# A graph layer's residual add: the x rows join the selection in PSUM by an identity product on TensorE, and VectorE closes a group with one operation instead of two

## What was changed

`t_win` and the semaphore `fin_done` go. In `select`, between the first and the second of the four products, PE multiplies the 42 `x` rows by a 42 x 42 identity and accumulates them into the first 128 columns of the same PSUM rows. DVE's `finish` keeps its first operation, which now writes `res`; the second is dropped. `select` and `select_again` wait for `res_done` where they waited for `fin_done`, and PE waits for the `x` rows where DVE did.

```diff
+            def add_x(g):
+                pe.wait_ge(xw_in[g % AHEAD], 16 * (g // AHEAD + 1))
+                pe.matmul(sel_ps[g % 2][0:WN, 0:F], ident[0:WN, 0:WN], x_win[:, g % AHEAD, :], start=False, stop=False)
+
             def select(g):
                 pe.wait_ge(S_["st_evac"], g + 1)
                 pe.wait_ge(S_["L_done"], g + 1)
-                wait(pe, "fin_done", g - 1)
+                wait(pe, "res_done", g - 1)
                 for t in range(GT):
+                    if t == 1:
+                        add_x(g)
                     i = pe.matmul(sel_ps[g % 2][0:WN, 0:F + 1], L[:, g % 2, t, :], ST[:, g % 2, t, :],
...
-                wait(pe, "fin_done", g)
+                wait(pe, "res_done", g)
...
             def finish(g):
                 k = g % 2
                 dve.wait_ge(S_["sel_done"], g + 1)
-                dve.wait_ge(xw_in[g % AHEAD], 16 * (g // AHEAD + 1))
-                dve.scalar_tensor_tensor(t_win[:, k, :], b2_rows[0:WN, :], sel_ps[k][0:WN, F:F + 1], sel_ps[k][0:WN, 0:F],
-                                         ALU.mult, ALU.add).then_inc(S_["fin_done"], 1)
-                dve.wait_ge(S_["fin_done"], g + 1)
                 wait(dve, "out_stored", 16 * (g - RS + 1))
-                dve.tensor_tensor(res[:, g % RS, :], t_win[:, k, :], x_win[:, g % AHEAD, :], ALU.add).then_inc(S_["res_done"], 1)
+                dve.scalar_tensor_tensor(res[:, g % RS, :], b2_rows[0:WN, :], sel_ps[k][0:WN, F:F + 1], sel_ps[k][0:WN, 0:F],
+                                         ALU.mult, ALU.add).then_inc(S_["res_done"], 1)
```

More of the change, by code:

```diff
@@ L141, in gnn_kernel @@
         ST = sb("ST", [P, 2, GT, F + 1], f32)
-        t_win = sb("t_win", [WN, 2, F], f32)
         res = sb("res", [WN, RS, F], f32)
@@ L160, in gnn_kernel @@
             rel_T rel_col_ready rows_stored anyw_ready dve_small
-            px_done gi_done h_done m_done scan_done onehot_done tr_done st_evac L_done L_merge_done sel_done fin_done res_done
+            px_done gi_done h_done m_done scan_done onehot_done tr_done st_evac L_done L_merge_done sel_done  res_done
             out_stored released
```

## The computation

```python
h = relu(layernorm(x))
feat = concat([h[dst], h[src] - h[dst]])
messages = relu(feat @ W1 + b1) @ W2 + b2
out = segment_max(messages, dst, num_segments=6250)
out = where(isneginf(out), 0, out)
return x + out
```

## Baseline

| what | value |
|---|---|
| time, median of 3 runs | 998.91 us (998.23 to 998.92) |
| profiled execution, its own time | 998.03 us |
| its span | 996.2 us |
| PE busy | 841.3 us (84%) |
| POOL busy | 742.8 us (75%) |
| DVE busy | 527.7 us (53%) |
| ACT busy | 297.4 us (30%) |
| chain that ended last | POOL 70%, issue 23%, DMA 3%, PE 3% |

### Its profile

The page is one execution under the profiler, slowest core; times in us unless marked ns, Lnnn a source line. Parts: engine busy times, 40 slices in busy tenths (PEclk is TensorE's granted clock), DMA queues, the critical chain, the costliest instruction groups (busy, mean ns, idle before and its releaser), DMA issues.

```text
span 996.2 us, 18276 instructions
## 1 busy us (share of the span) xinstructions
PE 841.3 (84%) x4904; PEld 564.9 (57%) x4904; DVE 527.7 (53%) x1321; ACT 297.4 (30%) x543; POOL 742.8 (75%) x791
## 2 busy tenths in 40 slices
PE   3666399999999999999999978787878877788787
PEld 3565266666666666666666645454555555555454
DVE  5864355565556555655565544454444444444443
ACT  4873222223222332223222322222222222222222
POOL 6777777777777777777777777777777777777773
PEclk9986599999999999999999999999999999999999
DMA  9557655555555555554555544444444444444431
GB/s 224 170 183 216 186 134 136 140 140 136 138 139 140 138 136 137 140 143 135 135 140 141 137 122 122 121 121 123 120 121 121 121 122 121 122 121 122 121 84 35
DMA packets 109880, 134.52 MB, mean 135 GB/s; under 512 B 50969, under 2 KB 68195, under 8 KB 109589
## 3 DMA queue, kind: packets, MB, share of 16 engines
q1 hardware_dynamic: 71754, 74.00, 27.3%
q0 software_dynamic: 25024, 51.30, 20.4%
q10 hardware_dynamic: 13000, 8.05, 2.8%
HBM read 120.63 MB, written 15.82 MB: 137 GB/s over the span
## 4 chain that ended last, share of the span: by engine, by line
POOL 70%; issue 23%; DMA 3%; PE 3%; ACT 0%; POOLq 0%; DVE 0%; SPq 0%
POOL G L332 41%; POOL x_sb L332 25%; POOL G L321 3%; DMA x_sb<-q_table,idx_all 1%; PE bank L646 1%; DMA G<-q_table,idx_all 1%; PE bank L652 1%; PE bank L666 1%; DMA src_row<-in_src_dram 0%; PE bank L658 0%; PE bank L581 0%; POOLq L70 0%; PE bank L637 0%; PE bank L676 0%; ACT H L556 0%
## 5 line engine op out<-in xcount | busy, mean ns | idle before, releaser
L332 POOL DMA_INDIRECT G<-q_table,idx_all x452 | 428.3, 948 | 137.7 <-issue 136.8
L835 DVE TENSOR_TENSOR_SCAN S<-rowbuf,S,bank 128x512 f32<-128x512 bf16 x195 | 249.4, 1279 | 401.3 <-PE bank L652 401.3
L332 POOL DMA_INDIRECT x_sb<-q_table,idx_all x288 | 273.5, 950 | 87.8 <-issue 86.6
L556 ACT ACTIVATE H<-bank,b_col 128x512 f32<-128x512 f32 x196 | 134.7, 687 | 641.6 <-PE bank L646 292.9
L666 PEld LDWEIGHTS bank<-ST,L 128*42 128x42 f32 x1568 | 160.8, 117 | 152.6 <-ACT ST L562 144.5
L652 PE MATMUL bank<-H,w_sb 128*128 128x512 f32 x392 | 225.4, 658 | 23.3 <-ACT H L556 0.3
L666 PE MATMUL bank<-ST,L 128*42 128x129 f32 x1568 | 212.2, 277 | 0.7 <-ACT ST L562 0.7
L646 PE MATMUL bank<-ident,G 128*128 128x128 f32 x988 | 145.2, 291 | 40.8 <-DMA G<-q_table,idx_all 40.7
L646 PEld LDWEIGHTS bank<-ident,G 128*128 128x128 f32 x988 | 121.7, 193 | 67.7 <-DMA G<-q_table,idx_all 50.5
L658 PE MATMUL bank<-ident,S 128*128 128x128 f32 x784 | 120.9, 278 | 0.0
L562 ACT ACTIVATE ST<-bank 128x512 f32<-128x512 f32 x196 | 115.6, 590 | 4.3 <-PE bank L658 4.2
(11 more groups left out here) (85 smaller groups left out, 291.8 us busy)
## 6 DMA issues: line engine op xcount, KB each, us to landing
rowbuf<-rows_dram SPq DMA_DIRECT2D x196, 256.0 KB
G<-q_table,idx_all POOLq DMA_INDIRECT x452
p_win<-p_planes SPq DMA_DIRECT2D x196, 31.5 KB
x_sb<-q_table,idx_all POOLq DMA_INDIRECT x288
x_win<-in_x_dram SPq DMA_DIRECT2D x196, 21.0 KB
out_dram<-res ACTq DMA_DIRECT2D x194, 21.0 KB
p_planes<-p_part SPq DMA_DIRECT2D x12, 336.0 KB
out_dram<-in_x_dram ACTq DMA_DIRECT2D x1, 3125.0 KB, 13.9
```

Source lines behind the costliest of these rows:

```text
L332: pool.indirect_dma_start(edge_rows(g, t), None, q_table[:, :], idx_of(g * GT + t)).then_inc(signal, 16)
L556: act.activation(H[:, g % 2, :], A_ps[g % 2][:, :], ACT.Relu, bias=b1_col[:, :]).then_inc(S_["h_done"], 1)
L835: dve.tensor_tensor_scan(S[:, k, :], rowbuf[:, g % AHEAD, 1, :], M_ps[:, :], initial, ALU.add, ALU.max).then_inc(S_["scan_done"], 1)
```

## Measured

The edit cost 0.67% of the run time.

| what | before | after |
|---|---|---|
| time, median of 6 runs | 998.57 us (996.83 to 999.65) | 1005.05 us (1003.18 to 1007.56) |
| profiled execution's span | 996.2 us | 1003.7 us |
| PE busy | 841.3 us (84%) | 919.3 us (92%) |
| DVE busy | 527.7 us | 479.8 us |
| POOL busy | 742.8 us | 743.9 us |

The kernel became slower: ratio 1.0067, 95% interval 1.0056 to 1.0078. DVE lost the work that it was meant to lose, POOL kept its work, and PE's busy time grew by 78 us. Ratios here compare fast runs alone (of 25 runs of the kernel before that were taken with the experiments, one took 2635.02 us and is left out, and the others lie between 997.33 and 1000.41 us), and a ratio is not the quotient of two medians shown.

The account below looks back on a forecast made before the run. POOL's gathers were taken to bound the kernel, with PE's added 53 us falling into its waits and DVE's 55 us off the path. Only the tail's +0.2 us remained, giving about 999.1 us, range 997.8 to 1000.9.

Parts of the forecast that it names:

- What sets the end: POOL's gathers end the kernel at 20 groups per 100 us; PE, late at first, catches up near 760 us, not 560.
- the bound: On PE, an added product costing over 0.44 us a group would keep it from catching up before the gathers end.
- the price of the product: On PE, two more selection instructions a group cost about 0.27 us, from 1.08 us for eight: 53 us in all.
- The rival that came true: On PE, product over 0.44 us a group through non-overlapping weight load and wait; at 0.55 us, about 1020 us; chance 0.12.
- DVE's lost work: On DVE, the 55 us it loses were never on the path, and its relief should not speed the gathers.
- the work behind the last gather: At the kernel's end, the last two selections grow 0.27 us each and DVE's last 0.28 us operation goes: +0.2 us.

## Looking back

### Why the prediction was wrong: one product was priced without the two changes of shape around it

**The main cause.** PE's time for a group of 512 edges, from one selection to the next, grew from 4.00 to 4.47 us. The added f32 product itself accounts for 0.22 us of it; the other 0.25 us are two stops, places where the weight loads pause with no engine named that they wait for, because the product's weights are 42 x 42 (rows x columns) between products whose weights are 128 x 42. With the same product at 128 x 42 weights (the x rows in a buffer of 128 partitions, zero below row 42) the group took 4.22 us, the kernel 998.45 us, and the ratio to the kernel before was 1.0001 (0.9991 to 1.0010). The Trainium skill (TensorEngine Tiling (Array Packing), Key Properties) says that a change of tiling mode drains TensorE. The stops, about 0.12 us each, would fit that, but no run shows which mode TensorE was in.

**What sets the end: right for the kernel before, and the reason for the flip.** The prediction said that POOL's gathers end the kernel and that PE, late by some 22 groups at its start, catches up near 560 us. The trace before shows that. The prediction also gave the bound: an added product of more than 0.44 us a group would keep PE from catching up before the last gather. The trace before bears it out: PE takes up its first gathered rows at 122.6 us and those of its last group at 986.2 us, 195 steps of 4.43 us on average, 0.43 above 4.00. The measured 0.47 us is past it. So PE never waited for a gather (0.0 us, where it had waited 40.7 and 29.3 us before), and the kernel ended with PE's last group. Only the excess over that bound, and not 196 x 0.47 = 92 us, is seen in the time: PE's last group starts 7 us later, at 993.2 us, and the kernel takes 6.5 us more.

**The step that failed: the price of the product.** The prediction took a quarter of the selection's eight instructions, 1.08 us a group, as the price of two more: 0.27 us. The product cost 0.47 us where it stood, and 0.22 us between products of equal weights, so that mean fits neither. The sum had no term for the change of shape. A stop at such a change was in the trace before, at the selection's own end, where the weights go from 128 x 42 to 128 x 128 (timeline of the weight loads, the idle time before them in brackets):

```profile
442.04 0.82 PEld L666 LDWEIGHTS bank<-ST,L 128*42 128x42 f32 x8 [0.76 <-ACT ST L562]
443.05 0.97 PEld L646 LDWEIGHTS bank<-ident,G 128*128 128x128 f32 x8 [0.19 <-issue]
443.94 0.47 PEld L658 LDWEIGHTS bank<-ident,S 128*128 128x128 f32 x4
444.38 0.10 PEld L637 LDWEIGHTS bank<-onehot,p_win 126*128 126x128 bf16 x1
```

Where the shape stays, the next loads follow without idle time (no bracket). Where it goes from 42 columns to 128, they stop for 0.19 us with no engine to release them. The price can be estimated from the selection's 1.01 us: four products at the 0.22 us measured between equal shapes make 0.88, which leaves 0.13 us for the stop. Not every change of size stops the loads: from 128 x 128 to 126 x 128, the last row, there is no idle time. The runs show a stop between 128 rows and 42 and between 42 columns and 128; at what size it begins stays open.

**The rival that came true.** The prediction's way to slower was a product of over 0.44 us, "through a weight load and a wait that do not overlap", with a chance of 0.12. The part about the weight loads was right, though not its size (0.47 us and 1005 us, not 0.55 us and 1020 us); the wait was not: with PE's wait for the x rows moved ahead of the selection the kernel still took 1004.99 us, and with the wait left and the product removed the group was back at 4.00 us and the time at 998.09 us.

**DVE: right to about 0.1%.** The prediction said that DVE's lost work, 55 us by its sum and 48 us as measured, was not on the path. With the added product left out and DVE's one closing operation kept, the time was 998.09 us, 0.9989 (0.9979 to 0.9999) of that before, so that the 48 us of DVE's busy time are worth 0.2% at the most by that interval. The gathers ran at 80 or 81 per 100 us in the kernels before and after.

**The place decides.** With the 42 x 42 product behind the selection's last product, where the weights change shape anyway, only one stop is added: the group took 4.34 us, PE caught up at about 850 us, and the kernel took 998.24 us, ratio 0.9994 (0.9984 to 1.0004). The four prices order the outcomes:

| PE's time for a group | PE's wait for gathers | time | ratio to before |
|---|---|---|---|
| 4.00 us (before) | 70.0 us | 998.57 us | |
| 4.22 us (weights 128 x 42) | 37.1 us | 998.45 us | 1.0001 (0.9991 to 1.0010) |
| 4.34 us (42 x 42, behind the selection) | 12.7 us | 998.24 us | 0.9994 (0.9984 to 1.0004) |
| 4.47 us (42 x 42, between its products) | 0.0 us | 1005.05 us | 1.0067 (1.0056 to 1.0078) |

Within these intervals the time does not move while PE has waits for gathers to give up, and it moves when they are used up. The runs put the bound between 0.34 and 0.47 us a group, on either side of the 0.44 us that the prediction named. The prediction's +0.2 us for the work behind the last gather is smaller than these intervals and was not tested.

### What to carry to other kernels

When a product is put among others, compare the shapes of the weights and not only the columns that stream: keep the number of rows that its neighbours sum over (pad with zeros, as the 128 rows did here), or put it where the shape changes anyway. An engine that is behind at first and catches up later has a budget per group; work it out (here 0.44 us), and where the forecast term comes near it, price that term from a row with the same surroundings and not from a mean. A mean of busy time does not show such a change; idle time ahead of the weight loads with no releaser points at one. That idle time is not its price: 0.19 us of the loads' was about 0.12 us of PE's here.

### What the runs showed of the hardware

- A change of the weights' shape between 128 rows and 42 costs PE about 0.12 us, a cost that the mean of the product's instructions hardly shows: one f32 product (a pair of instructions) cost 0.47 us a group at 42 x 42 with two added changes, 0.34 us with one, and 0.22 us at 128 x 42 with none, while the mean of its instructions was 286, 286 and 273 ns. From 128 rows to 126 the loads show no stop.
- A wait that PE never had to stand at (no time is put down to it in these traces) showed no cost between two products of equal shape: the eight weight loads of the selection took 0.82 us with the wait among them and 0.82 us without, and a group 4.00 us either way.
